# A two-layer decoder on one core: gate weights spread by DMA instead of TensorE products, block-layout loads for the first transposes, each key head once, and instruction tables of their own for the start and the end

## The chip, the cores and the metric

The kernel runs on one core of one Trainium2 chip. The time is the device time of one execution in microseconds (us). Before the change it was 1343.81 us, the median of three runs (1342.85 to 1343.94). A lower number is better.

## The reference

Sixteen sequences of 128 tokens with 256 channels go through a two-layer decoder. After each of six blocks the result is added to its input and layer-normalised. Each sequence is computed for itself.

```python
x = _layernorm(x + _L0_attn_ref(x, ...))     # 16 heads of 16, causal
x = _layernorm(x + _L0_xattn_ref(x, ctx, ctx))   # no projections, keys and values are ctx itself, causal
x = _layernorm(x + _L0_ffn_ref(x, ...))      # 16 gated experts, q, k, v, o
x = _layernorm(x + _L1_attn_ref(x, ...))     # 16 query heads, 4 key heads
x = _layernorm(x + _L1_xattn_ref(x, ctx, ctx, mask, ...))  # linear attention with relu features
x = _layernorm(x + _L1_ffn_ref(x, ...))      # 704 wide, 8 LoRA experts, the best 2
```

Two of them matter here. In the gated experts block each token has a weight for each of 16 experts, and q, k and v are sums over the experts of weight times a projection of x:

```python
pe = jnp.einsum('nc,ech->neh', x, proj)
return jnp.einsum('ne,neh->nh', w, pe)
```

In the second layer's attention four query heads share one key head and one value head.

## The kernel before

The work is cut into five stages, each of which takes one sequence (a "turn") at a time: A is the two attentions of layer 0, M the gated experts, C the keys and values of the second cross attention from the context, B the two attentions of layer 1, and F the last feed-forward block. Everything is float32. All five engines run a table of steps. An entry such as `M5 wT@3` in ORDER_PE reads: in period t, do step wT of stage M for turn t-5, into PSUM bank 3. `periods` (L69) walks the same table for t from -2 to 23 and leaves out the entries whose turn does not exist, so the start and the end of the program are the steady table with holes. Nothing reorders this at run time: each engine issues in the order of its table and waits on semaphores, so an instruction that waits holds up everything behind it on its engine. SP's table sets the order of the DMAs in the same way.

The names that the change and the prediction touch:

- *Gate weights.* VectorE (DVE) computes 16 weights per token (M rt, L1121 to L1136) into m_pT. TensorE (PE) transposes them (M wT, L548), ScalarE (ACT) copies the result to m_p (M wt). Then every expert's row of 128 weights is needed on all 128 partitions: M wb (L556) does it with 16 products of a selection matrix `sel`, into four banks, and ACT copies the four banks to m_wbc (M wc, L812). GpSimd (POOL) multiplies m_wbc with the transposed tokens (M wx, L988), and the products with the expert weights follow on PE (M e.0 to M e.7, L568), four experts and half of the channels in each. POOL keeps only two of the eight m_wx buffers ahead. Later the same m_wbc is multiplied with the attention output (M wa, L995).
- *First transposes.* The tokens (a_xin) and the context (a_cx) are loaded row by row and transposed on PE (A xT0 and A cT, L433), then copied to a_xT and c_cxT by ACT.
- *Attention steps.* For each half of the heads: scores on PE (A sc0, A sc1, B sc, L455), mask and maximum on DVE (mk, mx, L1053 and L1059, four of each), exponentials on ACT (ex, L819, sixteen), ten block transposes on DVE (tp, L1071), then the products with the values on PE (pv, L465).
- *Key heads of layer 1.* The weight matrix b_xT is multiplied with (`wqk`, L439) holds each of the four key heads four times, so that the key projection (B k) is as wide as the query projection (B q).
- *SP.* First all weights of the experts and the context block are issued, then SP walks its table; the weights of later stages (late_weights) are issued with the context of turn 1.

Of the kernel before, what the change touches and what calls it, by code (L numbers as in the profile page):

```python
# [12 lines left out]
P = 128  # L13
D = 256
# [42 lines left out]
ORDER_DVE = """
A5 mk1.1 | A5 mx1.1 | A5 mk1.2 | A5 mx1.2 | M6 rs | A5 mk1.3 | B7 y4 | C6 v | A5 mx1.3 | B7 nm4 | M6 y | A5 tp1.0
M6 nm | F7 lg | A5 tp1.1 | F7 rt | B6 va | A5 rr1 | C6 kb | F7 xm | A5 y1 | F7 l.0 | F7 l.1 | F7 l.2 | A5 nm1
# [8 lines left out]
M5 wx.7 | B6 n3 | A4 n0  # L68
"""  # L69
ORDER_SP = """  # L70
F6 st | A2 lx | C4 lm | A1 lc
"""


def periods(table):

    steps = [step.strip().partition("@")[0].split() for step in table.replace("\n", "|").split("|") if step.strip()]
    for t in range(-2, SEQS + 8):
# [1298 lines left out]
```

## Time and profile before

| | |
|---|---|
| median of the runs | 1343.81 us |
| the profiled execution, its time | 1341.93 us |
| the profiled execution, its span | 1340.1 us |
| PE busy | 1233.7 us, 92% |
| DVE busy | 980.2 us, 73% |
| ACT busy | 722.9 us, 54% |
| POOL busy | 457.7 us, 34% |

The span runs from the first to the last instruction; the execution's own time is 1.8 us more. Busy time is that of instructions on the engine; waits are not in it. PE holds two kinds of instruction, matrix products (PE) and loads of the stationary operand (PEld), which overlap. TensorE's clock has two levels here, 1.2 and 2.4 GHz; the mean granted clock of 0.957 says that it ran at the upper one in most of the span.

### The profile page before, as it was taken

What the parts mean: (1) busy time and instruction counts of PE and PEld (TensorE: products, weight loads), DVE (VectorE), ACT (ScalarE), POOL (GpSimd) and SP (SyncE); (2) the same over time, 40 slices, a digit from 0 to 9 for tenths busy, and PEclk for the clock granted to TensorE, in tenths of its full rate; (3) what the DMA queues carried; (4) which work ended last, traced back from release to release, by engine and by line L of the source; (5) the groups of instructions that cost most, each with busy time, mean ns of one, the idle gap of its engine ahead of it and who ended that gap; (6) DMA issues with size and microseconds to landing.
All of it is one profiled execution on the core that took longest, in us unless ns stands there. A gap on an engine that the chain in (4) does not pass through costs nothing.

```text
span 1340.1 us, 26218 instructions
## 1 busy us (share of the span) xinstructions
PE 1233.7 (92%) x9562; PEld 962.5 (72%) x9562; DVE 980.2 (73%) x2199; ACT 722.9 (54%) x2607; POOL 457.7 (34%) x581
## 2 busy tenths in 40 slices
PE   3388899999999999999999999999999999999947
PEld 2256587786868787786868777786868778786735
DVE  5545778787887878777887878778887878784433
ACT  3233548464655748464655747465655747463422
POOL 0032334433342534433342433433342433433312
PEclk8587899999999999999999999999999999999958
DMA  8600000000000000000000000000000000000000
GB/s 288 201 5 4 6 5 5 9 6 9 5 1 9 5 9 6 9 6 8 6 1 9 5 9 6 9 6 9 5 1 9 5 9 2 5 1 4 1 5 5
DMA packets 19151, 23.81 MB, mean 18 GB/s; under 512 B 4816, under 2 KB 16848, under 8 KB 19024
## 3 DMA queue, kind: packets, MB, share of 16 engines
q1 hardware_dynamic: 19024, 22.13, 5.0%
q8 instruction: 78, 1.28, 0.4%
q14 instruction: 49, 0.40, 0.1%
HBM read 20.03 MB, written 2.10 MB: 17 GB/s over the span
## 4 chain that ended last, share of the span: by engine, by line
PE 81%; DVE 6%; issue 2%; ACT 2%; POOL 0%; DVEq 0%; ACTq 0%
PE ps L568 24%; PE ps L596 8%; PE ps L439 7%; PE ps L445 7%; PE ps L735 6%; PE ps L455 4%; PE ps L725 4%; PE ps L465 4%; DVE probsT L1071 4%; PE ps L745 3%; PE ps L433 3%; PE ps L748 3%; PE ps L686 2%; PE ps L626 2%; PE ps L556 1%
## 5 line engine op out<-in xcount | busy, mean ns | idle before, releaser
L568 PE MATMUL ps<-wmoe,m_wx 128*128 128x384 f32 x1024 | 345.3, 491 | 1.2 <-DVE f_rmT L1247 1.1
L568 PEld LDWEIGHTS ps<-wmoe,m_wx 128*128 128x128 f32 x1024 | 193.2, 191 | 129.6 <-issue 7.5
L1071 DVE STREAM_TRANSPOSE probsT<-a_probs 32x512 f32<-32x512 f32 x320 | 224.4, 701 | 7.1 <-ACT a_probs L819 2.4
L988 POOL TENSOR_TENSOR m_wx<-m_wbc,m_xT 128x512 f32<-128x512 f32 x128 | 161.8, 1268 | 188.5 <-PE ps L568 135.9
L819 ACT ACTIVATE a_probs<-a_probs,a_nmax 128x128 f32<-128x128 f32 x512 | 197.5, 391 | 16.5 <-DVE a_nmax L1059 16.3
L1010 POOL TENSOR_TENSOR f_gu<-f_gu 128x384 f32<-128x384 f32 x96 | 94.0, 1000 | 118.8 <-ACT f_gu L909 118.8
L963 POOL TENSOR_TENSOR a_ve<-a_mv,eps 128x1 f32<-128x1 f32 x32 | 6.1, 191 | 324.6 <-DVE a_mv L1045 324.6
L596 PE MATMUL ps<-wmo,m_wbc 128*128 128x256 f32 x512 | 115.7, 379 | 0.5 <-POOL m_wbc L995 0.5
L1071 DVE STREAM_TRANSPOSE probsT<-b_probs 32x512 f32<-32x512 f32 x160 | 112.3, 702 | 2.4
L1053 DVE TENSOR_TENSOR a_probs<-ps,mask 128x512 f32<-128x512 f32 x128 | 86.1, 683 | 27.6 <-PE ps L455 27.0
L596 PEld LDWEIGHTS ps<-wmo,m_wbc 128*128 128x128 f32 x512 | 96.1, 190 | 13.2 <-POOL m_wbc L995 0.7
L995 POOL TENSOR_TENSOR m_wbc<-m_wbc,m_aoT 128x512 f32<-128x512 f32 x64 | 79.4, 1269 | 71.9 <-ACT m_aoT L812 71.9
L819 ACT ACTIVATE b_probs<-b_probs,b_nmax 128x128 f32<-128x128 f32 x256 | 99.1, 389 | 0.8 <-DVE b_nmax L1059 0.5
L725 PE MATMUL ps<-f_xT,wgu 128*128 128x128 f32 (+1 forms) x768 | 98.3, 278 | 0.0
L819 ACT ACTIVATION_READ_ACCUMULATOR a_probs<-a_probs,a_nmax 128x1 f32 x512 | 97.7, 191 | 0.0
L735 PE MATMUL ps<-f_rm,wb 128*128 128x256 f32 (+1 forms) x384 | 93.7, 380 | 3.4 <-DVE f_rm L1233 2.0
L725 PEld LDWEIGHTS ps<-f_xT,wgu 128*128 128x128 f32 (+1 forms) x768 | 89.6, 184 | 3.1 <-issue 3.0
L1059 DVE TENSOR_REDUCE a_nmax<-a_probs 128x4 f32<-128x512 f32 x128 | 85.8, 681 | 2.2
L1241 DVE TENSOR_TENSOR f_gu<-ps,f_gu 128x512 f32<-128x512 f32 x96 | 65.9, 687 | 27.7 <-PE ps L735 21.4
L848 ACT ACTIVATE m_qkv<-ps 128x128 f32<-128x128 f32 x16 | 4.4, 278 | 147.0 <-PE ps L568 147.0
L735 PEld LDWEIGHTS ps<-f_rm,wb 128*128 128x128 f32 (+1 forms) x384 | 65.5, 181 | 12.7 <-DVE f_rm L1233 2.5
L745 PE MATMUL ps<-f_gu,wad 128*128 128x256 f32 x192 | 60.6, 397 | 1.0 <-POOL f_gu L1010 0.9
(249 smaller groups left out, 2320.6 us busy)
## 6 DMA issues: line engine op xcount, KB each, us to landing
wmoe<-in_moe_qkv SPq DMA_DIRECT2D x8, 768.0 KB, 9.8
a_xin<-in_x SPq DMA_DIRECT2D x16, 128.0 KB, 2.1
a_cx<-in_ctx SPq DMA_DIRECT2D x16, 128.0 KB, 2.0
wmo<-in_moe_o SPq DMA_DIRECT2D x1, 2048.0 KB, 20.8
out<-f_res SPq DMA_DIRECT2D x16, 128.0 KB, 1.7
wgu<-in_f_gu SPq DMA_DIRECT2D x1, 1408.0 KB, 8.3
wqkv<-in_w_qkv SPq DMA_DIRECT2D x1, 768.0 KB, 4.7
wb<-in_f_b SPq DMA_DIRECT2D x1, 704.0 KB, 10.0
```

The costliest lines, as they stand in the source:

```text
L439: mm = nc.tensor.matmul(b[:, m * P:(m + 1) * P], w[:, c, o + m * P:o + (m + 1) * P], src[:, c, :], start=(c == 0), stop=(c == KC - 1))
L445: mm = nc.tensor.matmul(b[:, 0:n], src[:, c, :], w(c), start=(c == 0), stop=(c == KC - 1))
L568: mm = nc.tensor.matmul(b[:, 0:3 * H0], M.wx[:, n % RING, j * P:(j + 1) * P], wmoe[:, c, G * g + j, :], start=(n == 0 and j == 0), stop=(n ...
L596: mm = nc.tensor.matmul(b[:, 0:D], M.wbc[:, g, j * P:(j + 1) * P], wmo[:, G * g + j, :], start=(g == 0 and j == 0), stop=(g == G - 1 and j ...
L725: mm = nc.tensor.matmul(b[0:w, m * P:(m + 1) * P], wgu[:, c, o:o + w], F.xT[:, c, :], start=(c == 0), stop=(c == KC - 1))
L735: mm = nc.tensor.matmul(b[0:w, m * 2 * P:(m + 1) * 2 * P], wb[:, o:o + w], xam[:, m, :, :], start=True, stop=True)
L745: mm = nc.tensor.matmul(ha[:, 0:2 * P], wad[0:w, f, :], g3(f)[:, 1:3, :], start=(f == 0), stop=(f == FC - 1))
L819: a = nc.scalar.activation(p, p, ACT.Exp, bias=S.nmax[:, 4 * j + n:4 * j + n + 1], accum_out=S.rsum[:, h:h + 1])
L988: nc.gpsimd.tensor_tensor(M.wx[:, n % RING, :].rearrange("p (j t) -> p j t", j=G), M.wbc[:, g, :].rearrange("p (j t) -> p j t", j=G), M.xT ...
L1010: nc.gpsimd.tensor_tensor(g3(f), g3(f), u3(f), ALU.mult).then_inc(F.h_sb, 1)
L1053: nc.vector.tensor_tensor(S.probs[:, j, :].rearrange("p (h k) -> p h k", h=4), bank(step, j)[:, :].rearrange("p (h k) -> p h k", h=4), mas ...
L1071: v = nc.vector.transpose(probsT[cols, :, :].rearrange("p g (h q) -> p (g h) q", q=P)[:, :, rows], S.probs[rows, :, :].rearrange("p g (h k ...
```

## The change

1. *Gate weights.* The 16 weights per token are transposed as before (now 16 rows instead of four groups of 32), copied by ACT, and stored to an 8 KB DRAM buffer `gate` (M ws). SP waits for the store, and then issues four loads that each read four rows of it and write them to all 128 partitions of m_wbc (M wb). The products M wb on PE, the four copies M wc on ACT and the tiles `sel` and `pick` are gone.
2. *First transposes.* x and the context are loaded a second time in a block layout (a_xq, a_cq): four loads each, of 32 partitions, in runs of 32 numbers (128 bytes), so that DVE's 32x32 block transpose of the whole 128x256 tile (A xt, A ct) gives a_xT and c_cxT. The transposes on PE and the copies on ACT are gone.
3. *Key heads once.* The weights of B k are loaded so that each key head stands once; the product is half as wide, and so is its copy. The columns of q, the values and the rows of `wo1` are permuted to fit by twelve and four loads in place of one each.
4. *Tables.* The steady table is rewritten and used for t from 7 to 18. The start and the end have tables of their own (HEAD_..., TAIL_...), written out with turns.
5. Two reciprocals no longer stall DVE at their own end; the wait moves to the step that uses them.

```diff
+FROM, TO = 7, 19
+HEAD_PE = """
+A0 q@7 | A0 v@4 | A0 k@3 | A0 sc0@1276 | A0 rT@6 | A0 pv0@4 | A0 pj@5 | A0 xT@4 | A0 sc1@5673 | A0 pv1@1 | A0 oT@1
...
+HEAD_SP = """
+A0 lq | A0 lc | A1 lq | A0 lx | A1 lc | A2 lq | M0 ws | M0 wb | A1 lx | A2 lc | C0 lm | M1 ws | M1 wb | C1 lm | A3 lq
...
+ORDER_SP = """
+C5 lm | A3 lq | M5 ws | A4 lx | M5 wb | A3 lc | F7 st
...
+        def quadrants(t, i):
+            return seq(t, i).rearrange("(a j) (c b n) -> b j c a n", a=G, b=G, n=32)
+        def blocks(t, b):
+            return t[32 * b:32 * b + 32, :].rearrange("j (c a n) -> j c a n", c=KC, a=G)
...
+                def a_quadrants():
+                    if A.turn:
+                        sp.wait_ge(A.xT0_sb, nth(A.xT0_sb, 0))
+                        for b in range(G):
+                            load(blocks(A.xq, b), quadrants(x, A.turn)[b, :, :, :, :], A.xq_ld)
+                        sp.wait_ge(A.cT_sb, nth(A.cT_sb, 0))
+                        for b in range(G):
+                            load(blocks(A.cq, b), quadrants(ctx_in, A.turn)[b, :, :, :, :], A.cq_ld)
+                def m_weights_stored():
+                    sp.wait_ge(M.wT_sb, nth(M.wT_sb, 1))
+                    sp.dma_start(gate, M.wT).then_inc(M.w_st, 16)
+                def m_weights_spread():
+                    sp.wait_ge(M.w_st, nth(M.w_st, 16))
+                    if M.turn:
+                        sp.wait_ge(M.mo_ps, nth(M.mo_ps, 0))
+                    for g in range(G):
+                        load(M.wbc[:, g, :], gate[G * g:G * g + G, :].rearrange("e t -> (e t)").unsqueeze(0).broadcast_to([P, BANK]), M.w_ld[g])
...
-                def m_weights_spread():
-                    pe.wait_ge(M.wT_sb, nth(M.wT_sb, 1))
-                    b = [opened("M wb", M.wbc_sb, g + 1, g) for g in range(G)]
-                    for j in range(G):
-                        for g in range(G):
-                            r = slice(32 * g, 32 * g + 32)
-                            mm = nc.tensor.matmul(b[g][:, j * P:(j + 1) * P], sel[r, j, :], M.wT[r, :],
-                                                  start=True, stop=True, tile_position=(32 * g, 0))
...
                 def b_k():
-                    rows_projected(opened("B k", B.k_sb, 1), wqk1, D, B.xT, B.k_ps)
+                    projected_rows(opened("B k", B.k_sb, 1), wqk1, D, 1, B.xT, B.k_ps)
...
-                    pool.wait_ge(M.wbc_sb, nth(M.wbc_sb, g + 1))
+                    pool.wait_ge(M.w_ld[g], nth(M.w_ld[g], 16))
...
+                def a_x0_turned():
+                    if A.turn:
+                        dve.wait_ge(A.score_ps, nth(A.score_ps, -G))
+                    dve.wait_ge(A.xq_ld, nth(A.xq_ld, 16 * G))
+                    nc.vector.transpose(flat(A.xT), A.xq[:, :]).then_inc(A.xT0_sb, 1)
```

Three places show how the order moves. The first is DVE at the start of the program, from the first instruction after the preparation to the block transposes of sequence 0 (probsT). Before:

```order
L1087 COPY a_va<-ps 128x8x2x16
L1053 TENSOR_TENSOR a_probs<-ps,mask 128x512
L1059 TENSOR_REDUCE a_nmax<-a_probs 128x4
L1053 TENSOR_TENSOR a_probs<-ps,mask 128x512 x2
L1059 TENSOR_REDUCE a_nmax<-a_probs 128x4
L1053 TENSOR_TENSOR a_probs<-ps,mask 128x512
L1059 TENSOR_REDUCE a_nmax<-a_probs 128x4 x2
L1077 RECIPROCAL a_rsum<-a_rsum 128x16
L1078 COPY a_x<-a_rsum 128x256
L1071 STREAM_TRANSPOSE probsT<-a_probs 32x16x32 x10
```

The end of the same stretch now, from the context transpose of sequence 0:

```order
L1213 STREAM_TRANSPOSE c_cxT<-a_cq 128x256
L1171 TENSOR_TENSOR a_probs<-ps,mask 128x512
L1177 TENSOR_REDUCE a_nmax<-a_probs 128x4
L1207 STREAM_TRANSPOSE a_xT<-a_xq 128x256
L1213 STREAM_TRANSPOSE c_cxT<-a_cq 128x256
L1195 RECIPROCAL a_rsum<-a_rsum 128x16
L1196 COPY a_x<-a_rsum 128x256
L1189 STREAM_TRANSPOSE probsT<-a_probs 32x16x32 x10
```

The a_xT and c_cxT behind the last maximum are those of sequence 1; they stand ahead of the reciprocal and the ten transposes of sequence 0, and wait for the loads of a_xq and a_cq.

The second place is where SP issues those loads. xf is the last weight of the context block, wqk the first of the late weights. Before:

```order
L352 DMA xbo<-in_x_bo 128x256
L352 DMA xf<-in_x_f 128x2x128
L352 DMA a_cx<-in_ctx 128x256
L352 DMA wqk<-in_w_qk 128x2x512
L352 DMA wv<-in_w_v 128x2x64
```

Now:

```order
L468 DMA xbo<-in_x_bo 128x256
L468 DMA xf<-in_x_f 128x2x128
L468 DMA a_xq<-in_x 32x8x32 x4
L468 DMA a_cq<-in_ctx 32x8x32 x4
L468 DMA a_cx<-in_ctx 128x256
L468 DMA wqk<-in_w_qk 128x4x16 x12
```

The block loads of sequence 1 stand behind all weights of the experts and of the context block.

The third is PE in the steady table, between the transpose of the gate weights (m_pT) and the first expert products (wmoe, M e.0). Before:

```order
L548 MATMUL ps<-cst,m_pT 128x128
L725 MATMUL ps<-f_xT,wgu 64x128 x4
L735 MATMUL ps<-f_rm,wb 64x256 x2
L556 MATMUL ps<-m_p,sel 128x128 x16
```

Behind these stood the last three pairs of products of the feed-forward block (f_gu), the four score groups (A sc0), and M e.0. Now:

```order
L689 MATMUL ps<-cst,m_pT 16x128
L865 MATMUL ps<-f_rm,wb 128x256 x2
L855 MATMUL ps<-f_xT,wgu 64x128 x4
L865 MATMUL ps<-f_rm,wb 64x256 x2
L588 MATMUL ps<-a_xT,wqkv 128x128 x4
L875 MATMUL ps<-f_gu,wad 128x256
L878 MATMUL ps<-wd,f_gu 128x256
L604 MATMUL ps<-a_xT,a_qe 128x128 x4
```

The spread is gone; the fifth LoRA product (f_rm, wb) and the key projection A k (a_xT, wqkv) now stand between the transpose and M e.0, behind them as before the three pairs and the scores.

## Rows read from the trace of the kernel before

**Rows 1.** Stretches: window, length, busy PE PEld DVE ACT POOL (count), clock, DMA share, GB/s.
```profile
0.00:175.40 175.40, 114.59 (x809) 83.41 (x810) 100.33 (x212) 63.69 (x265) 38.05 (x48) 0.79 0.28 96
175.40:1082.60 907.20, 895.66 (x7156) 703.29 (x7158) 729.63 (x1632) 541.79 (x1956) 340.75 (x432) 1.00 0.02 6
1082.60:1340.00 257.40, 223.41 (x1612) 175.82 (x1600) 150.23 (x356) 117.43 (x387) 78.85 (x101) 0.92 0.01 4
```

**Rows 2.** PE by time, a steady period: start, us, line, tiles, shapes, records.
```profile
732.25 1.16 PE L439 MATMUL ps<-b_xT,wqk 128*128 128x128 f32 x8
733.25 0.38 PE L433 MATMUL ps<-cst,a_qo 128*128 128x128 f32 x2
733.46 0.38 PE L433 MATMUL ps<-cst,a_xin 128*128 128x128 f32 x2
...
744.34 1.03 PE L735 MATMUL ps<-f_rm,wb 128*128 128x256 f32 x4
745.21 0.59 PE L745 MATMUL ps<-f_gu,wad 128*128 128x256 f32 x2
...
747.80 0.27 PE L548 MATMUL ps<-cst,m_pT 128*128 128x128 f32 x1
...
749.88 1.17 PE L556 MATMUL ps<-m_p,sel 32*128 32x128 f32 x32
750.99 0.70 PE L745 MATMUL ps<-f_gu,wad 128*128 128x256 f32 x2
...
755.15 2.82 PE L568 MATMUL ps<-wmoe,m_wx 128*128 128x384 f32 x8
```

**Rows 3.** ACT and POOL by time, the same period.
```profile
749.32 0.26 ACT L812 ACTIVATE m_p<-ps 128x128 f32<-128x128 f32 x1
...
752.37 2.48 POOL L988 TENSOR_TENSOR m_wx<-m_wbc,m_xT 128x512 f32<-128x512 f32 x2
```

**Rows 4.** DMA issues: size of one, us from issue to landing.
```profile
a_xin<-in_x SPq DMA_DIRECT2D x16, 128.0 KB, 2.1
...
out<-f_res SPq DMA_DIRECT2D x16, 128.0 KB, 1.7
...
wo<-in_w_o SPq DMA_DIRECT2D x2, 256.0 KB, 5.0
...
xf<-in_x_f SPq DMA_DIRECT2D x1, 128.0 KB, 6.7
```

**Rows 5.** DVE and SP by time, the start.
```profile
19.25 0.69 DVE L1053 TENSOR_TENSOR a_probs<-ps,mask 128x512 f32<-128x512 f32 x1 [2.40 <-PE ps L455]
...
27.24 0.25 DVE L1077 RECIPROCAL a_rsum<-a_rsum 128x16 f32<-128x16 f32 x1 [3.01 <-ACT a_probs L819]
27.74 7.16 DVE L1071 STREAM_TRANSPOSE probsT<-a_probs 32x512 f32<-32x512 f32 x10
...
33.87 0.43 SPq L352 DMA_DIRECT2D xf<-in_x_f  x1
```

**Rows 6.** Stretches around one store, and a load with the mask's.
```profile
703.00:706.30 3.30, 3.27 (x47) 2.56 (x46) 1.41 (x5) 1.49 (x5) 0.00 (x0) 1.00 0.14 45
...
706.30:711.00 4.70, 4.32 (x41) 3.68 (x39) 1.60 (x5) 3.35 (x11) 0.74 (x2) 1.00 0.12 28
```

**Rows 7.** PE and DVE by time, the rest of the start.
```profile
79.47 21.58 PE L568 MATMUL ps<-wmoe,m_wx 128*128 128x384 f32 x64
...
102.42 0.42 DVE L1083 TENSOR_TENSOR a_qo<-ps,a_qe 128x256 f32<-128x256 f32 x1 [7.01 <-PE ps L465]
```

**Rows 8.** PE and DVE by time, the end.
```profile
1253.46 0.38 PE L433 MATMUL ps<-cst,b_x 128*128 128x128 f32 x2
...
1263.88 0.69 DVE L1053 TENSOR_TENSOR b_probs<-ps,mask 128x512 f32<-128x512 f32 x1 [0.39 <-PE ps L455]
...
1280.12 7.16 DVE L1071 STREAM_TRANSPOSE probsT<-b_probs 32x512 f32<-32x512 f32 x10
...
1287.38 1.94 PE L465 MATMUL ps<-probsT,b_va 128*32 128x128 f32 x32 [6.43 <-issue]
```

More of the change, by code:

```diff
@@ L69 @@
+A2 lx | A3 lc
 """
 ORDER_SP = """
-F6 st | A2 lx | C4 lm | A1 lc
+C5 lm | A3 lq | M5 ws | A4 lx | M5 wb | A3 lc | F7 st
 """
-def periods(table):
-    steps = [step.strip().partition("@")[0].split() for step in table.replace("\n", "|").split("|") if step.strip()]
-    for t in range(-2, SEQS + 8):
-        for stage, step in steps:
-            turn = t - int(stage[1:])
-            if 0 <= turn < SEQS:
-                name, _, part = step.partition(".")
-                yield stage[0], turn, f"{stage[0]} {name}", [int(part)] if part else []
+TAIL_SP = """
@@ new lines, with entries @@
+A15 lx | C14 lm | M14 ws | M14 wb | M15 ws | M15 wb | C15 lm | F12 st | F13 st | F14 st | F15 st
+"""
+def entries(head, table, tail):
+    for text, t in [(head, None)] + [(table, t) for t in range(FROM, TO)] + [(tail, None)]:
+        for entry in text.replace("\n", "|").split("|"):
+            if entry.strip():
+                (stage, step), banks = entry.partition("@")[0].split(), entry.strip().partition("@")[2]
+                yield stage[0], int(stage[1:]) if t is None else t - int(stage[1:]), step, banks
@@ L86, with periods @@
+def periods(*tables):
+    for stage, turn, step, _ in entries(*tables):
+        name, _, part = step.partition(".")
+        yield stage, turn, f"{stage} {name}", [int(part)] if part else []
 class Stage:
@@ L413, in _ @@
                 context_weights()
-                for stage, turn, step, part in periods(ORDER_SP):
+                for stage, turn, step, part in periods(HEAD_SP, ORDER_SP, TAIL_SP):
                     stages[stage].turn = turn
@@ L647, in b_scores @@
                     pe.wait_ge(B.k_sb, nth(B.k_sb, 1))
[L648 removed]
+                    scores(B, "B sc", 0, lambda r, c: B.kT[r, 0, :])
                 def b_rep():
@@ L803, in _ @@
                 }
-                for stage, turn, step, part in periods(ORDER_PE):
+                for stage, turn, step, part in periods(HEAD_PE, ORDER_PE, TAIL_PE):
                     stages[stage].turn = turn
@@ L947, in _ @@
                 }
-                for stage, turn, step, part in periods(ORDER_ACT):
+                for stage, turn, step, part in periods(HEAD_ACT, ORDER_ACT, TAIL_ACT):
                     stages[stage].turn = turn
@@ L1027, in _ @@
                 }
-                for stage, turn, step, part in periods(ORDER_POOL):
+                for stage, turn, step, part in periods(HEAD_POOL, ORDER_POOL, TAIL_POOL):
                     stages[stage].turn = turn
@@ L1296, in _ @@
                 }
-                for stage, turn, step, part in periods(ORDER_DVE):
+                for stage, turn, step, part in periods(HEAD_DVE, ORDER_DVE, TAIL_DVE):
                     stages[stage].turn = turn
```

246 lines of the change are left out of this document (170 added, 76 removed).

## The prediction, made before the changed kernel ran

> **What bounds the kernel now.** I read the table of busy time first: PE is busy for 92% of the span, the next engine, DVE, for 73%. A share over the whole span says little, so I cut the span at one recurring event, the transpose of the q and k of the expert block (M qkT) of turn 1 and of turn 13 [rows 1]. The middle stretch holds twelve turns in 907.2 us, 75.6 us each, and PE is busy in 895.66 of them: 1.0 us per turn is idle, and the clock is at its upper level. There PE is the bound. In the start (175.4 us) PE is idle for 60.8 us and in the end (257.4 us) for 34.0; both run partly at the lower clock. There the bound is a chain of latencies through DVE and ACT. So I work out three sums, against the profiled span of 1340.1 us.
>
> **The middle, what PE loses.** Each from the distance between starts [rows 2]: the spread of the gate weights 749.88 to 750.99, 1.11 us; the two transposes of x and of the context 0.21 each, as from 733.25 to 733.46; half of the key projection, whose eight records take 732.25 to 733.25, so 0.50. Together 2.03 us per turn. On ACT the four copies of 512 and two of 256 go; ACT is busy 541.79 of 907.2 us [rows 1] and I count nothing for it. DVE gets two block transposes of 128x256 per turn. Ten of 32x512 take 7.16 us, 0.72 each [rows 5]; with half the columns each of the new ones is between 0.36 and 0.72. DVE is busy 729.63 of 907.2 us [rows 1], so 1.4 us more is covered in the sum, but not everywhere: the values' product with the second probabilities waits for DVE's transposes already, and in the new PE order it stands about 0.6 us earlier relative to the transposes it needs (the half key projection and a transpose are no longer in its way, and one base product is moved). I add 0.4 us per turn of new waits (0 to 1.0, or up to -0.3 if the rewritten order removes the present ones). Net 12 x (2.03 - 0.4) = 19.6 us less.
>
> **The gate weights' new way.** It must fit between the transpose of the weights and the first expert products. That distance was 755.15 - 747.80 = 7.35 us [rows 2]. The spread's 1.11 leaves it, one LoRA product (744.34 to 745.21, 0.87) and the key projection A k (eight records, as at 732.25, 1.00) come in: 8.1 us of PE work. The chain in its place: transpose 0.27 [rows 2], copy 0.26 [rows 3], store 1.7, load, and the first POOL product, half of 2.48, 1.24 [rows 3]. A store of 128 KB lands in 1.7 us and a load of 128 KB in 2.1 [rows 4]. A 256 KB load has no row in an empty queue; from below it is 2.1, from above the 5.0 of wo, which stood behind other weights [rows 4]. I take 2.6, near the idle row: twice the rows, 58 ns each over 16 engines, are 0.5 us more. Sum 6.1, with handoffs about 6.4 us. The cover is 8.1, so it costs nothing, and it starts to cost when the load takes over 4.3 us; with 5.0 it is 0.7 us late per turn. The three other loads have 5.2 us per two groups of expert products, and a megabyte in 5.2 us is half of what the start's loads reach, so they are hidden. Where the cover goes, M e.0 waits, and everything behind it on PE. SP's own order does not interfere: the store waits behind the block loads of that period, which were issued long before, and only the load of x stands between the store and the spread, in a time in which SP would wait anyway.
>
> The Trainium skill ("DMA: Bandwidth & Descriptors", section "Anatomy of one DMA") puts about 2.0 us fixed and bytes over 436 GB/s on one DMA. By that, as an estimate, store and load would take 2.0 and 2.6 us, 4.6 together where my rows gave 4.3; the gap of 0.3 is inside the reserve. Its sentence that a completion is slow "especially when the write target is HBM" speaks against a way through DRAM, and the store of 1.7 us does not bear it out.
>
> **The start, a new wait.** DVE now turns x and context of sequence 1 right after the maxima of sequence 0 and ahead of its reciprocal and its ten transposes. Their block loads stand on SP behind all weights of experts and context. In the trace the last of these, xf, is issued at 33.87 [rows 5] and lands 6.7 us later [rows 4], at 40.6; the reciprocal of sequence 0 starts at 27.24 [rows 5]. DVE takes its instructions in order, so it sits there. How long depends on short runs. x and context in blocks are 2 x 1024 runs of 128 bytes, once ahead of the weights (sequence 0) and once behind them (sequence 1). One row of 1 KB costs 0.14 x 3.30 us x 16 engines / 128 = 58 ns, and the load with the mask (128 rows of 1 KB and 128 of 4 bytes) 0.12 x 4.70 x 16 = 9.0 us, 1.6 more than the store: 13 ns for a run of 4 bytes [rows 6]. A run of 128 bytes lies between; I take 25 ns, near the small end since most of the 58 is data. 2048 of them are 3.2 us of 16 engines. Then: 40.6 + 3.2 + 3.2 = 47.0, two transposes about 1.0, so the reciprocal starts at about 48.0, 20.8 us later. With 13 ns it is 1.7 + 1.7, 17.8 us; with 58 ns 7.4 + 7.4, 29.2 us. Nothing covers it: PE has only sequence 0 then. The twelve loads of wqk in runs of 64 bytes come behind it and are needed only by B, far later.
>
> **The start, what the new tables give back.** From the first expert products (79.47 [rows 7]) to M qkT of turn 1 (175.4) it takes 95.9 us now. In it DVE has four sets of ten transposes (28.6 us), four of maxima (21) and small work, and waits for PE: 7.01 us for the value products of sequence 1, because these stand behind all expert products [rows 7]. In the new table they stand behind the fifth. I followed the new tables with the durations of this trace: the second scores of sequence 1 begin some 3 us earlier, its last transposes end about 8 us earlier, M e.0 of turn 1 comes about 59 us after that of turn 0, and M qkT of turn 1 at 83.5, 12.4 us earlier. The value of such a walk is perhaps 6 us either way. Start: +20.8 - 12.4 = 8.4 us more.
>
> **The end.** From M qkT of turn 13 to the end it is 257.4 us. PE loses about 4 us in the two turns left. More lies in the last sequence's attention: its x is turned at 1253.46, its scores are read at 1263.88, and its ten transposes start only at 1280.12, with 6.4 us of PE idle before their product [rows 8]; in the start the same step, from the first mask at 19.25 to the transposes at 27.74 [rows 5], took 8.5 us where it is 16.2 here. The new table puts the feed-forward products of turn 14 behind the scores and DVE's maxima first, so I take 7.7 us for that, 4 us for scores that come earlier after the transpose of x, and 6 us for work of turn 14 that now fills idle PE and keeps its clock up (mean 0.92 in this stretch [rows 1]). Sum 22 us less; 8 if the exponentials still come late, 30 at best.
>
> **Sum.** 8.4 - 19.6 - 22 = -33.2; the execution's own time is 1.8 us over its span, so 1341.9 becomes 1308.7. The median of the runs lies 1.9 us above the profiled execution's 1341.9: 1310 us, rounded.
>
> **The rivals.**
> - *The start's wait does not come* (the block loads land by 27 us, or another order saves DVE). For it: DVE has nothing to do before 27.24 anyway, so every landing before that is free. Against it: SP issues xf, which comes first, only at 33.87 [rows 5]. 1310 - 21 = 1289 us.
> - *Short runs are dear.* The Trainium skill ("DMA: Bandwidth & Descriptors", section "Specifications") says that below 512 bytes an engine does a read-modify-write. The rows around the mask load do not show it, as 128 runs of 4 bytes cost little [rows 6]. With the 58 ns of a whole row the start's wait is 29.2 us and the time 1318; if a run costs twice that, the wait is 44 us and the time 1333.
> - *Waits take PE's place in the middle.* DVE is 80% busy there [rows 1]; with 0.8 us more, PE waits at the value products for as long as it gained, 1.5 us per turn instead of 0.4: 1310 + 13 = 1323 us. For it: PE and DVE are close behind each other at each value product. Against it: the new PE order puts 1 us more ahead of the first value product.
> - *The gate weights come late, slower than before.* All 128 rows of a load read the same 2 KB of DRAM, which no row shows. If that load takes 6.7 us, as xf in a full queue [rows 4], M e.0 is 2.4 us late, 16 x 2.4 = 38 us, 1348; from about 6.5 us on the kernel is slower than before. With 8 us it is 1369.
>
> **How the numbers follow.** A difference under 0.2% (2.7 us) can't be told from none. Chances: forecast 0.50 (1300 to 1318), no wait at the start 0.14, dear short runs 0.15, waits in the middle 0.14, late gate weights 0.07. The range takes in all but the far ends of the first and the whole of the last: 1290 to 1330. Faster 0.93, same 0.02, slower 0.05.
>
> **What the profile will show.** PE's groups for the spread and for a_xin and a_cx are gone. Twelve turns of the middle take about 73.9 us each; PE idles 1.4 us per turn. DVE idles from about 26 to 47 us, released by a DMA, with a_xT and c_cxT behind it; M e.0 of turn 0 comes near 100 us, M qkT of turn 1 near 184. The four loads of m_wbc land in 2.6 to 4 us, and M e.0 does not wait for POOL. I am wrong if DVE does not wait for a load in the start, if the expert products wait for m_wx in each turn, or if a turn of the middle takes over 74.8 us.

## The result and the profile after

The changed kernel takes 1338.68 us (median of nine runs, 1335.21 to 1341.37) where the kernel before took 1342.9 us beside it: a ratio of 0.9968, 95% interval 0.9957 to 0.9978. It is 4 us faster, and 33 us were forecast. The profiled execution took 1338.28 us with a span of 1336.5 us, so its sum stands 3.6 us under that of before.

The stretches, cut at the same event as in [rows 1] (the transpose of q and k of stage M, turns 1 and 13):

```profile
0.00:183.79 183.79, 106.37 (x726) 75.17 (x726) 100.68 (x216) 57.37 (x251) 38.22 (x48) 0.79 0.37 108
183.79:1089.55 905.76, 879.41 (x6691) 679.37 (x6688) 735.13 (x1655) 506.34 (x1884) 340.97 (x430) 1.00 0.09 24
1089.55:1336.50 246.95, 220.51 (x1512) 171.94 (x1510) 150.74 (x359) 109.54 (x374) 79.67 (x103) 0.95 0.04 13
```

The start is 8.4 us longer (8.4 forecast). The middle was 907.90 us from event to event and is 905.76: 2.1 us less, where 19.6 were forecast. The end was 256.8 and is 247.0: 9.9 less, where 22 were forecast. In the middle PE has indeed less to do (busy 879 against 896 us), and waits for nearly as much more: its idle time went from 11.5 to 26.4 us.

The start by time, DVE and then SP and PE (start, length, line, tiles, shapes, idle before and what ended it):

```profile
43.49 0.45 DVE L1207 STREAM_TRANSPOSE a_xT<-a_xq 128x256 f32<-128x256 f32 x1 [17.94 <-DMA a_xq<-in_x]
44.36 0.45 DVE L1213 STREAM_TRANSPOSE c_cxT<-a_cq 128x256 f32<-128x256 f32 x1 [0.42 <-DMA a_cq<-in_ctx]
44.73 0.21 DVE L1195 RECIPROCAL a_rsum<-a_rsum 128x16 f32<-128x16 f32 x1
...
35.83 0.43 SPq L468 DMA_DIRECT2D xf<-in_x_f  x1
36.30 3.40 SPq L468 DMA_DIRECT2D a_xq<-in_x  x4
39.75 2.82 SPq L468 DMA_DIRECT2D a_cq<-in_ctx  x4
...
45.32 2.07 PE L649 MATMUL ps<-wo,b_probs 128*128 128x256 f32 x4 [25.78 <-DVE a_x L1196]
```

The wait that was predicted is there: DVE sits idle for 17.9 us at the transpose of sequence 1, the reciprocal of sequence 0 comes at 44.7 instead of 27.2 [rows 5], and PE stands still for 25.8 us behind it.

PE by time in a steady turn of the middle, only the places at which it waits and the first expert product:

```profile
713.82 0.38 PE L579 MATMUL ps<-cst,m_qkv 128*128 128x128 f32 x2
...
719.26 0.41 PE L579 MATMUL ps<-cst,a_x 128*128 128x128 f32 x2 [0.68 <-ACT b_probs L1013]
...
740.73 1.08 PE L614 MATMUL ps<-probsT,a_vc 128*32 128x128 f32 x32 [0.82 <-issue]
...
743.15 0.65 PE L842 MATMUL ps<-cst,f_rm 128*128 128x128 f32 x4 [0.34 <-DVE f_rm L1356]
...
750.73 0.44 PE L579 MATMUL ps<-cst,m_x 128*128 128x128 f32 x2 [0.30 <-DVE m_x L1167]
...
764.00 8.01 PE L698 MATMUL ps<-wmoe,m_wx 128*128 128x384 f32 x24
...
788.90 0.38 PE L579 MATMUL ps<-cst,m_qkv 128*128 128x128 f32 x2
```

A turn is 75.08 us (788.90 - 713.82), of which PE is busy 72.94: it idles 2.14 us, at these four places. Before, a turn was 75.60 us with 74.70 busy, and PE idled 0.90 us, at two places. From the trace of the kernel before, PE by time:

```profile
707.73 0.71 PE L677 MATMUL ps<-b_qe,xf 32*128 32x256 f32 x8 [0.38 <-ACT b_qe L887]
...
731.24 1.08 PE L465 MATMUL ps<-probsT,a_vc 128*32 128x128 f32 x32 [0.42 <-issue]
```

DVE by time in the same turn of the changed kernel:

```profile
731.68 0.48 DVE L1280 SCALAR_TENSOR_TENSOR m_x<-ps,m_one,m_x 128x256 f32<-128x256 f32 x1 [1.07 <-PE ps L726]
...
732.76 3.54 DVE L1189 STREAM_TRANSPOSE probsT<-a_probs 32x512 f32<-32x512 f32 x5
...
737.05 3.58 DVE L1189 STREAM_TRANSPOSE probsT<-a_probs 32x512 f32<-32x512 f32 x5
...
742.80 0.29 DVE L1356 TENSOR_SCALAR f_rm<-f_sm 128x256 f32<-128x256 f32 x1
```

From the expert sum (731.68, which waits for PE) DVE works without a pause to f_rm (742.80 to 743.09), and PE's second value product (740.73) and its turn of the ranks (743.15) each stand right behind a result of it. From the expert sum to the turn of the ranks it is 11.47 us. This is the stretch from which the change takes 0.92 us of PE work per turn. The same places in the kernel before, DVE and PE by time:

```profile
722.20 0.48 DVE L1149 SCALAR_TENSOR_TENSOR m_x<-ps,m_one,m_x 128x256 f32<-128x256 f32 x1 [1.61 <-PE ps L596]
...
733.31 0.28 DVE L1225 TENSOR_SCALAR f_rm<-f_sm 128x256 f32<-128x256 f32 x1
...
733.90 0.60 PE L712 MATMUL ps<-cst,f_rm 128*128 128x128 f32 x4
```

There it was 722.20 to 733.90, 11.70 us, so the stretch got 0.23 us shorter. DVE's own chain is as long as it was (11.39 us to the end of f_rm before, 11.41 now). PE did not wait for f_rm before, but f_rm was only 0.31 us old when PE took it up (733.59 to 733.90).

The transfers, from the page and the view of DMA issues (KB each, median us from issue to landing):

```profile
DMA packets 69756, 44.73 MB, mean 33 GB/s; under 512 B 47232, under 2 KB 59520, under 8 KB 69632
m_wbc<-gate_weights SPq DMA_DIRECT2D x64, 256.0 KB, 4.0
a_xq<-in_x SPq DMA_DIRECT2D x64, 32.0 KB, 2.2
gate_weights<-m_p SPq DMA_DIRECT2D x16, 8.0 KB, 1.3
```

### The profile page after: what moved, and what is told of

Same layout as the page of the kernel before. It is cut to its first block, busy times and chain, and to the rows that moved or that the text cites. A ratio compares the mean times of both kernels' runs of the same rounds, so it can differ in the third digit from the quotient of the medians.

```text
span 1336.5 us, 25057 instructions
## 1 busy us (share of the span) xinstructions
PE 1206.3 (90%) x8922; PEld 926.5 (69%) x8922; DVE 986.6 (74%) x2228; ACT 673.2 (50%) x2509; POOL 458.9 (34%) x581
## 2 busy tenths in 40 slices
DMA packets 69756, 44.73 MB, mean 33 GB/s; under 512 B 47232, under 2 KB 59520, under 8 KB 69632
## 4 chain that ended last, share of the span: by engine, by line
PE 76%; DVE 12%; issue 4%; ACT 2%; SPq 2%; DMA 2%; POOL 1%; DVEq 0%; ACTq 0%
PE ps L698 25%; PE ps L726 9%; PE ps L594 6%; PE ps L865 6%; DVE probsT L1189 6%; PE ps L588 5%; PE ps L604 4%; PE ps L855 3%; PE ps L875 3%; PE ps L614 3%; PE ps L878 3%; PE ps L579 2%; PE ps L816 2%; SPq L468 2%; ACT b_probs L1013 1%
## 5 line engine op out<-in xcount | busy, mean ns | idle before, releaser
L726 PE MATMUL ps<-wmo,m_wbc 128*128 128x256 f32 x512 | 122.4, 390 | 1.8 <-POOL m_wbc L1113 1.8
L939 ACT ACTIVATE a_qe<-ps 128x256 f32<-128x256 f32 x16 | 6.1, 383 | 216.3 <-PE ps L579 216.3
L726 PEld LDWEIGHTS ps<-wmo,m_wbc 128*128 128x128 f32 x512 | 98.9, 196 | 15.6 <-issue 1.9
L855 PE MATMUL ps<-f_xT,wgu 128*128 128x128 f32 (+1 forms) x768 | 103.9, 285 | 0.0
L865 PE MATMUL ps<-f_rm,wb 128*128 128x256 f32 (+1 forms) x384 | 96.4, 389 | 4.8 <-DVE f_gu L1372 2.9
L855 PEld LDWEIGHTS ps<-f_xT,wgu 128*128 128x128 f32 (+1 forms) x768 | 93.3, 189 | 6.8 <-issue 4.4
```

Source lines behind the costliest of these rows:

```text
L726: mm = nc.tensor.matmul(b[:, 0:D], M.wbc[:, g, j * P:(j + 1) * P], wmo[:, G * g + j, :], start=(g == 0 and j == 0), stop=(g == G - 1 and j ...
L855: mm = nc.tensor.matmul(b[0:w, m * P:(m + 1) * P], wgu[:, c, o:o + w], F.xT[:, c, :], start=(c == 0), stop=(c == KC - 1))
L865: mm = nc.tensor.matmul(b[0:w, m * 2 * P:(m + 1) * 2 * P], wb[:, o:o + w], xam[:, m, :, :], start=True, stop=True)
```

## The experiments

Three questions were open: whether the start's wait is worth its length, why the middle gained 2 us and not 20, and why the end gained half. Runs 4 and 10 compute something else than the reference. Differences in us are between medians. A turn below is the distance between two transposes of q and k of stage M. All ratios are to the kernel before on the same chip; the changed kernel's is 0.9968.

**1. The start.** On DVE the two transposes of sequence 1 go behind the second ten transposes of sequence 0:

```diff
-... | A0 mx0.3 | A1 xt | A1 ct | A0 rr0 | ... | A0 tp1.0 | A0 tp1.1 | A0 rr1
+... | A0 mx0.3 | A0 rr0 | ... | A0 tp1.0 | A0 tp1.1 | A1 xt | A1 ct | A0 rr1
```

> One edit in DVE's table of the start: the two block transposes of sequence 1 (A1 xt, A1 ct) stand behind the second ten transposes of sequence 0 instead of ahead of its first reciprocal. Theory S (the start's wait for the block loads is on the path): the reciprocal of sequence 0 goes back from 44.7 us to about 27, M qkT of turn 1 from 183.8 to 166 to 170, the whole kernel 14 to 17 us faster than the changed kernel, about 1323. Rival (something behind it is late anyway: expert or context weights, or the clock): M qkT of turn 1 moves less than 5 us and the time stays within 5 us of 1339.

Measured: 1322.3 us, ratio 0.9866 (0.9845 to 0.9887), 16.4 us faster than the changed kernel (14 by the two ratios, since one of its five executions took 1330.67 us). DVE of this kernel:

```profile
27.73 0.25 DVE L1195 RECIPROCAL a_rsum<-a_rsum 128x16 f32<-128x16 f32 x1 [1.71 <-ACT a_probs L946]
```

M qkT of turn 1 comes at 169.88 us instead of 183.79. One exchange in a table undoes the wait. The point itself scatters: the five profiles with this start (runs 1, 5, 7, 8 and 9) have it at 166.0 to 169.9 us. So the wait cost 14 to 18 us there, and against before's 175.38 the start's new table is worth 5.5 to 9.4 us.

**2. A bank wait in the middle.** The 0.68 us ahead of A5 xT is a wait for ACT to empty the bank of the query features. An independent product is put into it:

```diff
-M6 ao@4 | A5 xT@5 | B7 nd@6 | A5 sc1@2054 | C6 v@3 | M6 o.0@7
+M6 ao@4 | C6 v@0 | A5 xT@5 | B7 nd@6 | A5 sc1@2354 | M6 o.0@7
```

> One step of PE's repeated table is moved: the value projection of the context (C6 v, 0.97 us) stands ahead of the turn of a_x (A5 xT) instead of behind the second scores, with bank 0 for it and bank 3 in place of bank 0 for the second scores. Nothing else. Theory W (in the middle PE's idle 0.68 us ahead of A5 xT, which waits for ACT's copies of the query features, lies on the closed chain that ends a turn): a turn goes from 75.08 to 74.4 us, twelve turns 8 us, the whole about 1330. Rival P (the idle is an artefact or the work is stretched elsewhere, or DVE takes the wait over at the value products): a turn stays at 75.0 to 75.1 and the time within 2 us of 1339.

Measured: 1326.22 us, ratio 0.9877 (0.9863 to 0.9891), 12.5 us faster. The steady turn, as the window of one turn (length; busy PE, PEld, DVE, ACT, POOL; clock; DMA share; GB/s):

```profile
704.65:778.87 74.22, 72.75 (x558) 56.17 (x557) 61.17 (x139) 42.30 (x157) 28.55 (x36) 1.00 0.09 24
```

0.86 us per turn, a little more than the wait itself. Turn 1, which took 79.05 us in the changed kernel, takes 74.63 here (the clock, below), so the twelve turns are 14.2 us shorter in the profiles; the start and the end are 2.1 us longer in sum.

**3. The keys.** The halved key projection is undone:

```diff
-                    projected_rows(opened("B k", B.k_sb, 1), wqk1, D, 1, B.xT, B.k_ps)
+                    b = opened("B k", B.k_sb, 1)
+                    for m in range(KC):
+                        for c in range(KC):
+                            mm = nc.tensor.matmul(b[:, m * P:(m + 1) * P], wqk1[:, c, D:D + P],
+                                                  B.xT[:, c, :], start=(c == 0), stop=(c == KC - 1))
+                    mm.then_inc(B.k_ps, 1)
...
-                    copied(B.kT[:, 0, :], bank("B k")[:, 0:P], B.k_ps, 1, B.k_sb)
+                    copied(B.kT[:, :, :], two(bank("B k")), B.k_ps, 1, B.k_sb)
```

> The halved key projection of stage B is undone: the same four products are made twice into the two halves of the bank and ACT copies both halves (the result does not change). It puts 0.50 us of PE work per turn back. Theory W (waits ate what PE no longer does: PE waits 0.34 us for f_rm right behind this place): a turn gets 0.1 to 0.25 us longer, the whole 2 to 4 us slower. Rival P (PE's work alone sets the turn): 0.50 per turn, 8 us slower. Rival Z (all of it is covered): within 1 us.

Measured: 1338.54 us, ratio 0.999 (0.9958 to 1.0022; one of its seven executions took 1354.03 us); the turn stays at 75.08 to 75.09 us, in the turns without another disturbance. Rival Z held, and W's own number was too large: 0.50 us of PE work, put back, costs nothing, and PE no longer waits ahead of the turn of the ranks.

**4. The traffic.**

```diff
+                            if A.turn > 2:
+                                load(A.xq[32 * b:32 * b + 32, 0:8], seq(x, A.turn)[32 * b:32 * b + 32, 0:8], A.xq_ld)
+                                continue
...
+                        if M.turn > 1:
+                            load(M.wbc[:, g, 0:16], gate[G * g:G * g + 1, 0:16].broadcast_to([P, 16]), M.w_ld[g])
+                            continue
```

> The repeated transfers are cut down with their number and waits kept: from turn 2 on a load of gate weights moves 16 columns instead of 512, and from sequence 3 on a block load moves 32x8 elements instead of a quarter of x or context, so that the output is not the reference's (old gate weights and old x are used). DMA traffic per turn falls from 1.3 MB and some 4,000 short runs to almost nothing. Theory W (no contention; the gate weights' way is covered): a turn stays at 75.1 us within 0.1, the whole within 2 us of 1339. Rival T (the transfers slow PE, DVE or POOL down, or the loads of gate weights are late): a turn falls by 0.5 us or more, the whole by 6 or more.

Measured: 1337.8 us, ratio 0.9961 (0.9946 to 0.9975), and a turn in which the clock stays up is 75.08 us. The view of its DMAs corrects the expectation, which let the short runs almost vanish:

```profile
DMA packets 46460, 27.21 MB, mean 20 GB/s; under 512 B 31104, under 2 KB 43392, under 8 KB 46336
```

Each row of a narrow load is still a packet. What fell are 17.5 MB and 16,128 of the short packets, and taking them away makes no turn shorter, so neither their bytes nor their number held one up; the 31,104 that stayed are not tested by this run.

**5. The first two together.**

> The edit of the start (A1 xt, A1 ct behind the second ten transposes of sequence 0 on DVE) and the edit of the repeated table (C6 v ahead of A5 xT on PE) together. Theory: they lie in different stretches and add up: M qkT of turn 1 at 170 us as with the first alone, a turn at 74.2 us as with the second alone, the whole 1322.3 - 12.5 = 1310. Rival: one takes back what the other gives (the turns of the middle are late by the clock or by the loads again): 1316 to 1322.

Measured: 1310.27 us, ratio 0.9769 (0.9757 to 0.9782). M qkT of turn 1 comes at 166.0 us, inside the scatter named under run 1, and a steady turn takes 74.22 us. They add up.

**6. PE work where PE bounds.** The value projection A v is made twice:

```diff
+                    for c in range(KC if A.turn else 0):
+                        nc.tensor.matmul(b[:, 0:D], A.xT[:, c, :], wqkv0[:, c, 2 * D:3 * D], start=(c == 0), stop=(c == KC - 1))
```

> The changed kernel with the value projection A v made twice into the same bank from sequence 1 on (four products of 128x256 more, 1.0 us of PE; the result does not change). It stands in the stretch between the first LoRA product and the first expert product. Theory D (the turn consists of stretches: from M y over the second ten transposes to the turn of the ranks DVE's chain sets it, in which extra PE work costs nothing; behind the first LoRA product PE sets it): here 0.8 to 1.0 us per turn, 12 to 15 us slower, about 1352, unlike the 0.50 us of keys, which cost nothing. Rival R (the turn is held by one chain of DVE and ACT everywhere): under 0.3 per turn, under 5 us.

Measured: 1357.38 us, ratio 1.0108 (1.0092 to 1.0123), 18.7 us slower. The shortest turns take 75.87 us, 0.79 more than 75.08, as expected. The whole lost more than the 12 to 15 us expected, as every second turn takes 77.5 to 78.0: the clock falls in them, which was not expected.

**7. Filling DVE's stretch.** On top of run 5, a base product from behind the B scores goes ahead of the second value products, and DVE's norm of a_x ahead of the first mask of B:

```diff
-B6 v@2 | A5 pv1@4 | B6 k@5 | ... | F7 l.0@2 | F7 l.1@5 | F7 l.2@4 | B6 sc@0237 | F7 b.4@5 | M5 xT@4
+B6 v@2 | F7 b.4@5 | A5 pv1@4 | B6 k@1 | ... | F7 l.0@2 | F7 l.1@0 | F7 l.2@4 | B6 sc@0237 | M5 xT@4
```

> Both edits as before, and PE's fifth base product (F7 b.4, 1.0 us) moved from behind the B scores to ahead of the second value products (A5 pv1), with banks 1 for B6 k and 0 for F7 l.1, and on DVE the norm of a_x (A5 nm1) ahead of the first mask of B. Theory D: PE's waits of 0.82 us ahead of pv1 and 0.34 ahead of the turn of the ranks are there because DVE's chain from the expert sum to the ranks is longer than PE's work beside it; work from behind fills them: a turn goes from 74.2 to 73.3 to 73.6, the whole to about 1300. Rival: PE gains nothing, as it then waits for m_x or for POOL's m_wx by as much: a turn stays at 74.0 to 74.3, 1308 to 1311.

Measured: 1304.55 us, ratio 0.9717 (0.9705 to 0.973), a turn 73.85 us. One of its six executions took 2454.19 us; the ratio leaves it out, and what happened in it is not known. Two waits of a turn are left in it:

```profile
715.49 0.63 PE L842 MATMUL ps<-cst,f_rm 128*128 128x128 f32 x4 [0.49 <-ACT b_xT L939]
723.30 0.62 PE L594 MATMUL ps<-simn,m_xT 128*128 128x16 f32 x4 [0.20 <-ACT m_xT L939]
```

The gain of 0.37 per turn is under the 0.6 to 0.9 expected: the wait of 0.82 is gone, but 0.49 stays ahead of the turn of the ranks, now with another releaser.

**8. Three waits of the end.** On top of run 5:

```diff
-C13 fk@6471 | F12 xT@6 | F12 r@63 | F12 b.0@1 | F12 b.1@7 | ... | F12 rT@7
+F12 xT@2 | C13 fk@6451 | F12 r@27 | F12 b.0@1 | F12 b.1@3 | ... | F12 rT@3
-C14 kv@4 | F13 r@26 | F13 b.0@3 | F13 b.1@5
+F13 r@06 | F13 b.0@3 | F13 b.1@5 | C14 kv@4
-F13 z | M15 e.0@2 | M15 e.1
+M15 e.0@2 | M15 e.1 | F13 z
```

> Both edits as in the run of the two, and three moves in PE's table of the end, each at a wait that this table alone has: the turn of f_x (F12) ahead of the context's features with a bank of its own, C14 kv behind two base products, F13 z behind two expert products. Theory E (the end gave less than forecast because its first two turns have waits of bank and order: 0.85, 0.58, 0.97 and 1.19 us): turns 13 to 15 together 2 to 3.5 us shorter, more where the clock then stays up, the whole 3 us faster than the two edits alone. Rival: the waits pass on to DVE's next result, within 1 us.

Measured: 1312.28 us, ratio 0.9777 (0.9764 to 0.979): no gain on run 5 (2 us slower by the medians, with overlapping intervals). The rival held in that the waits passed on. PE and POOL by time:

```profile
1080.11 0.58 PE L594 MATMUL ps<-wr,f_xT 128*128 128x8 f32 x4 [1.71 <-ACT f_xT L939]
...
1156.08 0.61 PE L594 MATMUL ps<-wr,f_xT 128*128 128x8 f32 x4 [1.25 <-ACT f_xT L939]
...
1192.08 0.19 POOL L1081 TENSOR_TENSOR f_ve<-f_mv,eps 128x1 f32<-128x1 f32 x1 [5.91 <-DVE f_mv L1163]
...
1194.19 10.59 PE L698 MATMUL ps<-wmoe,m_wx 128*128 128x384 f32 x32 [3.33 <-POOL m_wx L1106]
```

The two bank waits of run 5's first tail turn (0.85 and 0.58) came back as one longer wait for the copy of f_xT (1.71 us, where run 5 has 0.70). And the third move made things worse: with F13 z later, the inverse deviation of F13 (5.91 us idle on POOL) is late, and it stands in POOL's order ahead of the weighted tokens that PE needs.

**9. The repeated tables one turn longer.** On top of run 7:

```diff
-FROM, TO = 7, 19
+FROM, TO = 7, 20
```

and each table of the end begins one turn later.

> The kernel of the last but one run (start, C6 v, F7 b.4) with the repeated tables run one turn longer on every engine and the end's own tables begun one turn later. Theory E (the end gave less than forecast because its own tables put 2 to 3 us of waits into each of their first two turns, which the repeated tables don't have): turn 13 takes 73.9 us instead of 76.4, the rest as before, the whole 2 to 3 us faster than 1304.6, about 1302. Rival: the work that is missing at the end (no new sequence to load and start) makes that turn late whatever the order: within 1 us.

Measured: 1301.57 us, ratio 0.9697 (0.9684 to 0.9709). Turn 13 takes 73.86 us instead of 76.38. This is the fastest kernel: 37 us faster than the changed one and 3.0% faster than before.

**10. DVE's new transposes**, cut to 32 columns (and the same for the context):

```diff
-                    nc.vector.transpose(flat(A.xT), A.xq[:, :]).then_inc(A.xT0_sb, 1)
+                    n = D if A.turn < 3 else 32
+                    nc.vector.transpose(flat(A.xT)[:, 0:n], A.xq[:, 0:n]).then_inc(A.xT0_sb, 1)
```

> The changed kernel with DVE's two new block transposes (of x and of the context) cut from 128x256 to 128x32 from sequence 3 on, so that the output is not the reference's (only the first 32 columns are turned). It takes 0.4 to 0.6 us of DVE's work per turn away. Theory: DVE has room there (it waits 1.41 us for the value products behind them), a turn stays at 75.08 us and the time within 1.5 us of 1339. Rival (the new DVE work is what keeps a turn long): 0.3 to 0.6 less per turn, 1330 to 1334.

Measured: 1337.81 us, ratio 0.9954 (0.9939 to 0.9968); a turn in which the clock stays up is 75.07 to 75.08 us. DVE's new work costs a steady turn nothing.

**11. All of the PE work of DVE's stretch put back**, 0.93 us per turn, the second half of the keys and four transposes in the bank of F rT ahead of its wait:

```diff
                     b = opened("F rT", F.rmT_sb, 1)
+                    for n in range(4):
+                        nc.tensor.transpose(b[:, n * P:(n + 1) * P], wo0[:, n // 2, (n % 2) * P:(n % 2 + 1) * P], ident)
```

> The changed kernel with both pieces of PE work put back that the change takes from the place between the second value products and the turn of the ranks: the second half of the keys (0.50 us) and, as four transposes of a constant into the bank of F rT ahead of its wait, 0.43 us for the turns of x and context. The result does not change. Theory D (PE waits 0.34 us for DVE's f_rm there, so of these 0.9 us only what goes beyond the wait counts): 0.4 to 0.6 us per turn, 6 to 9 us slower than 1338.7, about 1346. Rival P (PE's work counts in full): 0.9 per turn, 13 to 15 slower. Rival Z (covered throughout): within 2 us.

Measured: 1348.64 us (1340.14 to 1356.8), ratio 1.0032 (1.0015 to 1.005). A turn in which the clock stays up is 75.28 us long, 0.20 more than 75.08, less than the 0.4 to 0.6 expected. The rest of the 10 us goes with the clock: in the profiled execution four turns take 78.5 to 78.9 us, and over the twelve executions the time rises from 1340.14 us at a mean granted clock of 0.960 to 1356.8 at 0.946. By the median the run looks like rival P or theory D, and only the turn decides: 0.93 us of PE work is worth 0.20.

**12. The reserve of the gate weights.** On top of run 9 the store is made twice, and the loads wait for the second:

```diff
                     sp.wait_ge(M.w_st, nth(M.w_st, 16))
+                    sp.dma_start(gate, M.wT).then_inc(M.w_st, 16)
+                    sp.wait_ge(M.w_st, nth(M.w_st, 32))
```

> The fastest kernel so far (e9_table, 1301.6 us) with the gate weights stored to DRAM twice in a row, the loads behind the second, so that they come one store later (0.3 us of issue and 1.3 us to landing). The result does not change. In that kernel POOL's first product starts when the first load lands and ends 0.44 us before PE takes it up. Theory G (the way of the gate weights is covered, but by under half a microsecond): M e.0 comes 1.6 - 0.4 = 1.2 us later in each turn, a turn takes 75.0 us instead of 73.9, the whole 16 to 20 us slower, about 1319. Rival H (there is more room, since PE only needs the first of four loads and catches up in the expert products): under 0.3 per turn, within 4 us.

Measured: 1316.95 us, ratio 0.9799 (0.9784 to 0.9813), 15.4 us slower (14 by the ratios), just under the 16 to 20 expected, but not in the way expected: neither theory holds as it stands. Most turns stay at 73.87 us, so there is more room than 0.44 us: in most turns of run 9 POOL's first product does not wait for the load, but stands behind POOL's own work. The loss sits in the start (M qkT of turn 1 at 173.2 instead of 166.2, of which up to 3.7 us can be the scatter named under run 1) and in three turns of 75.5 to 76.4 us. One of them by time, SP, POOL and PE:

```profile
735.68 0.32 SPq L520 DMA_DIRECT2D gate_weights<-m_p  x1
739.11 1.75 SPq L453 DMA_DIRECT2D m_wbc<-gate_weights  x4
...
742.27 2.51 POOL L1093 TENSOR_TENSOR m_wx<-m_wbc,m_xT 128x512 f32<-128x512 f32 x2 [2.24 <-DMA m_wbc<-gate_weights]
...
743.60 8.01 PE L685 MATMUL ps<-wmoe,m_wx 128*128 128x384 f32 x24 [1.61 <-POOL m_wx L1093]
```

Here the store of 8 KB took 3.43 us until SP went on, where it takes 1.35 in most turns, and M e.0 came 1.6 us late.

## Why the prediction was wrong, step by step

- **The start: right in its sum by luck, with both terms too large.** The wait is 17.5 us (44.73 - 27.24) and not 20.8, and what is left for the new table is 9.1 and not 12.4; the two misses of 3.3 us cancel. DVE was released at 43.5, 0.8 us after xf landed (35.83 + 6.9, its row among the DMA issues), where 47.0 was forecast. The block loads of sequence 0 moved xf's issue by 2.0 us (33.87 to 35.83), and those of sequence 1 were complete 0.8 us (x) and 1.6 us (context) behind xf's landing, where 3.2 us were put down for each sequence. So the short runs are not dear there, and that rival falls; run 4, in the turns behind the start, points the same way. The rival without a wait does not hold for this kernel, but run 1 made it true: 16 us, not 21.

- **The middle: the step that failed is "the middle, what PE loses".** It took all 2.03 us of PE work as time, because PE was idle for only 1.0 us per turn, and added 0.4 for new waits. The turn lost 0.52 us and not 1.63. Four windows of a steady turn show where (expert sum to the turn of the ranks, to M e.0, to M qkT, to the next expert sum; length and busy PE, PEld, DVE, ACT, POOL). Before:

```profile
722.20:733.90 11.70, 11.22 (x130) 10.50 (x129) 11.18 (x30) 4.59 (x16) 1.34 (x3) 1.00 0.01 1
733.90:755.15 21.25, 21.24 (x202) 17.79 (x200) 16.23 (x43) 17.64 (x46) 10.85 (x14) 1.00 0.02 7
755.15:780.18 25.03, 25.03 (x140) 15.56 (x141) 23.44 (x43) 11.50 (x55) 9.07 (x10) 1.00 0.00 1
780.18:797.80 17.62, 17.21 (x132) 14.80 (x130) 10.03 (x24) 11.44 (x49) 7.13 (x9) 1.00 0.06 17
```

Changed:

```profile
731.68:743.15 11.47, 10.31 (x122) 9.50 (x121) 10.95 (x29) 4.46 (x15) 0.74 (x2) 1.00 0.03 6
743.15:764.00 20.85, 20.55 (x167) 16.72 (x167) 17.38 (x45) 16.10 (x42) 9.54 (x13) 1.00 0.20 65
764.00:788.90 24.90, 24.90 (x140) 15.27 (x139) 22.00 (x39) 10.33 (x53) 9.76 (x10) 1.00 0.00 1
788.90:806.76 17.86, 17.18 (x133) 14.88 (x131) 10.93 (x28) 11.28 (x49) 8.47 (x12) 1.00 0.10 20
```

  The differences are -0.23, -0.40, -0.13 and +0.24, together the -0.52 measured. In the first stretch 0.92 of the 2.03 us went, the keys and the two transposes, but DVE's chain from the expert sum to the ranks times it as well; runs 3 and 11 put 0.50 and 0.93 us back for nothing and for 0.20, and run 7 gains by bringing work in. In the second the spread's 1.11 went and gave 0.40. Run 6 shows that PE's work counts in this stretch (1.0 us more costs 0.79). Of the 0.71 that is missing 0.30 is the new wait for m_x; the other 0.41 lies in longer distances between the rearranged steps, as the LoRA product that now stands behind the transpose of the gate weights, which takes 1.02 us where it took 0.87, and no run separates them. In the fourth the new order put a bank wait of 0.68 ahead of A xT where a wait of 0.38 stood; run 2 fills it, and its same stretch takes 16.99 us, 0.87 less.

  The rival of waits in the middle named 1.5 us per turn and the value products as the place. The size was nearly right (PE's idle time grew by 1.24 us per turn). The wait at the value products did grow, from 0.42 to 0.82 us, but DVE's new transposes, its reason, have no part in it (run 10), and the wait whose filling gave most is the one for a bank.

- **Over twelve turns** that is 13 of the 17.5 us missing in the middle. Four more are turn 1, from 183.79 to 262.84, 79.05 us, in which the clock fell for 6.8 us. The window around it, and the one ahead:

```profile
189.00:196.00 7.00, 6.42 (x54) 5.87 (x55) 2.23 (x5) 1.72 (x6) 5.62 (x5) 0.65 0.01 2
186.00:189.00 3.00, 2.90 (x27) 2.21 (x25) 1.63 (x5) 1.86 (x7) 0.74 (x2) 1.00 0.00 0
```

- **The gate weights: covered in most turns, and too sure of the numbers.** M e.0 does not wait for POOL in most turns, but it does in turns 2, 7 and 14 of the changed kernel:

```profile
237.94 8.01 PE L698 MATMUL ps<-wmoe,m_wx 128*128 128x384 f32 x24 [0.30 <-POOL m_wx L1106]
...
613.84 8.01 PE L698 MATMUL ps<-wmoe,m_wx 128*128 128x384 f32 x24 [0.26 <-POOL m_wx L1106]
...
1141.50 8.01 PE L698 MATMUL ps<-wmoe,m_wx 128*128 128x384 f32 x24 [0.78 <-POOL m_wx L1106]
```

  The store took 1.3 us (1.7 forecast), the loads 4.0 (3.1 to 4.9; 2.6 forecast, 4.3 named as the limit). The estimate took one load alone, and four are in flight together. The Trainium skill ("DMA: Bandwidth & Descriptors", section "Anatomy of one DMA") puts 2.0 us and bytes over 436 GB/s on a DMA, for DMAs issued from GpSimd, where these are issued from SP; for the megabyte of the four together that is 4.4 us, as an estimate, and the 4.0 measured is near it. The prediction also set aside its sentence that a completion is slow "especially when the write target is HBM". That was too quick: in the changed kernel the loads follow the store by 1.35 to 1.37 us in eleven turns and by 2.78 to 3.62 in five. The three turns above are among the five, and run 12 shows what such a store costs once the reserve is gone.

- **The end: 9.9 us and not 22.** The largest term was right. In the last sequence it is 15.7 us from the turn of x (1261.44) to the ten transposes (1277.16) where it was 26.7 [rows 8], 11.0 sooner against 11.7 forecast, and PE's wait of 6.43 us is gone. What failed is the term "PE loses about 4 us in the two turns left": turns 13 and 14 take 76.74 and 76.75 us where they took 75.60 and 73.48, 4.4 us longer in sum. The last stretch, from M qkT of turn 15 on, went from 107.7 to 93.5 us, 14.3 less where its three terms gave 17.7. Run 9 shows turn 13's length to be the doing of the end's own table: with the repeated table it takes 73.86. For turn 14 it is open: 6.8 us of it run at the lower clock, which costs up to 3.4 us, and what brings that on, the waits or the order, was not separated. Run 8 shows that the waits it moved came back elsewhere.

- **The forecast as a whole.** 33 us were summed from three stretches, of which the first came out, by luck, and the other two gave 12 of 41.6 us. The chances treated the stretches' misses as rivals of each other, while two of them came together. No run keeps the old order of the steady table with the new work, so what the order costs beside the bank wait is read from the trace and not tested.

## What to carry to other kernels

Before PE work is counted as time, look for what starts right behind it, and for how long its input has been ready: if another engine's result is only 0.3 us old there, as f_rm was, the work stands beside that engine's chain, and taking it away mostly makes a wait, even if there is none yet. Price a slot by adding work there, since an added product of known length shows it at once, and read the length of a turn in which the clock stays up, not the median. A rewritten order can cost as much as the work it saves. A wait whose releaser is a copy out of a bank is a matter of order and banks: here one moved step and one changed bank gave 0.86 us per turn.

## What was not expected of the hardware

- **A short wait may bring on a fall of the clock that costs more than the wait.** In the changed kernel's turn 1 the engine waited 0.68 us and the clock then went from the upper level (2.4 GHz) to the lower one (1.2) for 6.8 us; the turn took 79.05 us, 4.0 more than a steady one. The same fall at the same place repeats in turns 1 to 4 in the profiles of runs 4 and 11 (76.8 to 78.9 us), and in every second turn in run 6. In the six profiles with C v in that wait (runs 2, 5, 7, 8, 9, 12) turns 1 to 12 show none. But the wait is not enough by itself: the same 0.68 us stands in turns 2 to 12 of the changed kernel and in all twelve turns of run 3's profile, with the clock up. That the fall comes of the wait is likely and not shown. The scatter of the times goes with the mean granted clock: run 11 from 1340.14 us at 0.960 to 1356.8 at 0.946, run 3 from 1337.04 at 0.958 to 1354.03 at 0.946. In the changed kernel, which scatters by 6 us, the link is weaker (0.958 at 1335.21 us, 0.953 at 1340.48, 0.956 at 1341.37).
- **A store of 8 KB to DRAM is either 1.35 us or up to 3.6 us** until its loads are issued, in five of sixteen turns of the changed kernel and in one of run 9. Which turns have the slow kind repeats: turns 0, 2, 7 and 11 are among them in the changed kernel and in runs 1, 2, 4, 5, 8 and 10, while runs 3, 6 and 11 share with these only turn 0 and, in run 6, turn 7. What separates the two kinds is open.
- **16,128 packets under 512 bytes and 17.5 MB more or less made no difference that could be measured** (run 4: 0.9961 against 0.9968).
